# The restart row of a segmented sum: from one SBUF row of 384 columns to PSUM rows of 192

**Profile.** The page is one execution under the profiler, slowest core; times in us unless marked ns, Lnnn a source line. Parts: engine busy times, 40 slices in busy tenths (PEclk is TensorE's granted clock), DMA queues, the critical chain, the costliest instruction groups (busy, mean ns, idle before and its releaser), DMA issues.

```text
span 497.2 us, 5119 instructions
## 1 busy us (share of the span) xinstructions
PE 385.7 (78%) x1500; PEld 217.3 (44%) x1500; DVE 403.8 (81%) x484; ACT 337.9 (68%) x601; POOL 367.0 (74%) x288
## 2 busy tenths in 40 slices
PE   4999899785989659987877699886646775665984
PEld 1336667552545235553443355543323442332653
DVE  2441555459989999799899989999999989889865
ACT  1124453488678867676898868896986696798281
POOL 3005660068889889699989999989889999997911
PEclk9999999798899788997887899987997797798798
DMA  8770000093000136100003550000056100000000
GB/s 317 184 162 1 1 2 2 4 343 165 1 1 1 62 131 255 63 1 4 1 0 128 189 192 1 8 20 0 1 191 237 80 1 25 1 1 0 0 25 24
DMA packets 11611, 35.10 MB, mean 71 GB/s; under 512 B 2384, under 2 KB 6272, under 8 KB 11360
## 3 DMA queue, kind: packets, MB, share of 16 engines
q1 hardware_dynamic: 11184, 33.99, 20.0%
q10 hardware_dynamic: 400, 0.79, 0.5%
HBM read 33.40 MB, written 1.38 MB: 70 GB/s over the span
## 4 chain that ended last, share of the span: by engine, by line
PE 28%; DVE 26%; POOL 25%; issue 14%; ACT 6%; DMA 1%; DVEq 0%; POOLq 0%; ACTq 0%
PE PS L609 18%; DVE PS L1361 12%; POOL big L481 11%; POOL big L487 9%; PE PS L860 5%; DVE big L1376 3%; PE PS L759 2%; DVE big L1370 2%; ACT PS L1047 1%; DVE PS L1367 1%; DVE big L1460 1%; DMA bc<-in_cw_dram 1%; POOL big L525 1%; ACT big L1056 1%; DVE big L1322 1%
## 5 line engine op out<-in xcount | busy, mean ns | idle before, releaser
L860 PE MATMUL PS<-big,eighth 128*128 128x384 f32 x384 | 163.8, 563 | 61.5 <-POOL big L487 60.3
L481 POOL TENSOR_TENSOR big<-big,bc 128x768 f32<-128x768 f32 x96 | 174.6, 1831 | 2.8 <-DMA bc<-bc_rows 2.7
L1361 DVE TENSOR_TENSOR_SCAN PS<-PS,big 128x768 f32<-128x768 f32 x96 | 168.5, 1755 | 7.8 <-ACT PS L1047 5.6
L860 PEld LDWEIGHTS PS<-big,eighth 128*128 128x128 f32 x384 | 79.9, 218 | 131.4 <-POOL big L487 79.8
L1047 ACT ACTIVATE PS<-big,Aneg 128x384 f32<-128x384 f32 x192 | 103.8, 573 | 40.1 <-DVE big L1376 26.3
L487 POOL TENSOR_TENSOR big<-big,bc 128x768 f32<-128x768 f32 x60 | 108.7, 1812 | 27.9 <-DVE big L1370 27.6
L1056 ACT ACTIVATE big<-big,guard,Ahalf 128x380 f32<-128x380 f32 x192 | 122.3, 690 | 0.0
L1370 DVE SCALAR_TENSOR_TENSOR big<-big,PS 128x768 f32<-128x768 f32 x60 | 57.0, 950 | 5.4
L446 POOL TENSOR_TENSOR big<-bc,cst_sb 96x1536 f32<-96x1536 f32 x8 | 22.0, 2752 | 42.6 <-ACT bc L957 32.3
L609 PE MATMUL PS<-big 128*64 128x34 f32 (+3 forms) x400 | 40.6, 278 | 1.5 <-ACT big L1190 1.5
L609 PE MATMUL PS<-big,w_in_sb 96*128 96x384 f32 x96 | 37.2, 528 | 1.5 <-DVE big L1322 0.8
(11 more groups left out here) (165 smaller groups left out, 472.4 us busy)
## 6 DMA issues: line engine op xcount, KB each, us to landing
bc<-bc_rows SPq DMA_DIRECT2D x32, 768.0 KB, 4.1
bc<-in_x_cols_dram SPq DMA_DIRECT2D x3, 512.0 KB, 6.7
bc<-in_x_cols_dram SPq DMA_DIRECT2D x1, 1536.0 KB, 9.0
big<-in_f_in_dram SPq DMA_DIRECT2D x1, 768.0 KB, 11.4
out_dram<-h SPq DMA_DIRECT2D x4, 192.0 KB, 2.0
bc<-in_cw_dram ACTq DMA_DIRECT2D x1, 576.0 KB, 5.8
h<-in_bo_dram SPq DMA_DIRECT2D x3, 192.0 KB, 15.4
w_in_sb<-in_w_in_dram SPq DMA_DIRECT2D x1, 576.0 KB, 15.1
```

The lines of the kernel that those rows point to most:

```text
L481: P.tensor_tensor(pair(vR[:, g % VRING]), part(du, q, m).unsqueeze(1).broadcast_to([128, PAIR, QT]), rows_of(g, 0), ALU.mult).then_inc(sem ...
L860: ins = pe.matmul(y_sum, eighth[:, :], vR[:, g % VRING, QT * e:QT * (e + 1)], start=False, stop=True, skip_group_check=True)
L1361: V.tensor_tensor_scan(h_, h_, vR[:, g % VRING], 0.0, ALU.mult, ALU.add).then_inc(sem("scan_done"), 1)
```

**Starting point.**

| | before |
|---|---|
| median of 3 runs | 499.66 us (499.45 to 500.16) |
| profiled execution, its own time | 499.07 us |
| its span | 497.2 us |
| VectorE (DVE) busy | 403.8 us (81%) |
| GpSimd (POOL) busy | 367.0 us (74%) |
| TensorE (PE) busy | 385.7 us (78%) |
| ScalarE (ACT) busy | 337.9 us (68%) |
| chain that ended last | PE 28%, DVE 26%, POOL 25%, issue 14%, ACT 6% |
| 104 to 450 us: DVE busy, POOL busy | 323.0 us, 314.5 us of 346 |
| `sum_later` scan, shortest, median, longest | 0.931, 1.931, 2.895 us |

**Computes.**

```python
def _selective_scan(u, delta, A, B, C, D):
    dA = jnp.einsum('bld,dn->bldn', delta, A)
    dB_u = jnp.einsum('bld,bld,bln->bldn', delta, u, B)
    dA_shift = jnp.concatenate([dA[:, 1:], jnp.zeros_like(dA[:, :1])], axis=1)
    dA_cumsum = jnp.exp(jnp.cumsum(dA_shift[:, ::-1], axis=1)[:, ::-1])
    xs = jnp.cumsum(dB_u * dA_cumsum, axis=1) / (dA_cumsum + 1e-12)
    y = jnp.einsum('bldn,bln->bld', xs, C)
    return y + u * D
...
x_dbl = xc @ W_x
delta, Bm, Cm = jnp.split(x_dbl, [DT_RANK, DT_RANK + N], axis=-1)
delta = jax.nn.softplus(delta @ W_dt + b_dt)
y = _selective_scan(xc, delta, A, Bm, Cm, D_param)
```

**Modification.**

`keep` shrinks from 384 to 192 columns (two sequences). Before the step loop VectorE copies it into unused columns of the second bank of each of the two state sets, and ScalarE's first `decay` waits for these copies. Each `sum_later` is two scans of 192 columns; the first of the kernel reads `keep` in SBUF, the other eleven read the PSUM copy in the set that the current step's scan has just used. The copies are placed behind VectorE's last `add_bo` in program order, and wait for the last `aoT_sb`, since bank 4 holds attention outputs until then.

```diff
--- before.py
+++ after.py
@@ -58,6 +58,7 @@
 SCORES0_AT = 2
 STEP = CT * QT
 PW = PAIR * QT
+HALF = QT // 2
 
 
 
@@ -209,7 +210,7 @@
 
         h = sb("h", [128, NQ * NTL, D])
         bc = sb("bc", [128, BLOCK, PAIR, 2, QT])
-        keep = sb("keep", [128, QT])
+        keep = sb("keep", [128, HALF])
         SLOTS, RINGS = 0, 10 * STEP
         MIX = RINGS + (VRING + GRING) * PW
         REST = MIX + STEP + NTL * D + 3 * QT
@@ -300,6 +301,10 @@
 
         def state_of(g, e):
             return states(g)[:, QT * e:QT * (e + 1)]
+
+        def kept(s):
+
+            return bank(2 + 2 * s)[:, PW - 512:PW - 512 + HALF]
 
         def place(g):
 
@@ -1203,6 +1208,7 @@
             for g in range(FIRST_STEP, 0):
                 beside(g)
             act.wait_ge(sem("edges_set"), 1)
+            act.wait_ge(sem("keep_set"), 1)
             decay(0)
             guarded = 0
             for g in range(LAST_STEP):
@@ -1230,7 +1236,7 @@
             V.memset(magic[:, 0:1], MAGIC)
             V.memset(magic[:, 1:2], -MAGIC)
             link(V.memset(keep[:, :], 1.0))
-            link(V.memset(keep[:, :].rearrange("p (b l) -> p b l", b=QB)[:, :, L - 1:L], 0.0))
+            link(V.memset(keep[:, :].rearrange("p (b l) -> p b l", l=L)[:, :, L - 1:L], 0.0))
             link(V.memset(wsum[:, :], 0.0))
             dve.wait_ge(sem("ld_v"), 16 * LOADS["v"])
             av = Aneg[:, :, :].rearrange("p n m -> p (n m)")
@@ -1348,10 +1354,12 @@
                 V.scalar_tensor_tensor(part(u, q, j), part(du, q, j), 1.0, job_bank("cv", q, j)[:, 0:QT],
                                        ALU.add, ALU.mult).then_inc(sem("left_cv"), 1)
 
-            def sum_later(q, m):
+            def sum_later(q, m, keeping):
                 job_left(dve, "dt", q, m)
-                V.tensor_tensor_scan(part(later, q, m)[:, ::-1], keep[:, ::-1], part(delta, q, m)[:, ::-1],
-                                     0.0, ALU.mult, ALU.add).then_inc(sem("later_ready"), 1)
+                for c in range(0, QT, HALF):
+                    ins = V.tensor_tensor_scan(part(later, q, m)[:, c:c + HALF][:, ::-1], keeping[:, ::-1],
+                                               part(delta, q, m)[:, c:c + HALF][:, ::-1], 0.0, ALU.mult, ALU.add)
+                ins.then_inc(sem("later_ready"), 1)
 
 
             def scan(g):
@@ -1476,7 +1484,7 @@
 
                 for m in range(CT):
                     for q in due("later%d" % m, g):
-                        sum_later(q, m)
+                        sum_later(q, m, kept(g % 2))
 
             def after(g):
 
@@ -1555,7 +1563,12 @@
                     conv(0, 1)
                 if i == 8:
                     V.memset(gR.rearrange("p s (r l) -> p (s r) l", l=L)[:, :, L - 1:L], 1.0).then_inc(sem("edges_set"), 1)
-                    sum_later(0, 0)
+                    sum_later(0, 0, keep[:, :])
+            dve.wait_ge(sem("aoT_sb"), PAIRS)
+            for s in range(2):
+                ins = V.tensor_copy(kept(s), keep[:, :])
+            ins.then_inc(sem("keep_set"), 1)
+            dve.wait_ge(sem("keep_set"), 1)
             for g in range(FIRST_STEP, 0):
                 amid(g)
                 after(g)
```

**Estimate beforehand.** The prediction took VectorE to set the pace from the recurrence's first step to about 450 us, with GpSimd nearly as full. Its sum was 499.66 - 6.4 + 2.2 = 495.5 us, range 492.8 to 498.5.

**Outcome.** New time over old: 0.9898, so faster.

The changed kernel took 494.47 us in the median of four runs (491.14 to 495.39) against 499.56 us for the kernel before (499.38 to 500.16, four runs): a ratio of 0.9898, 95% interval 0.9868 to 0.9928. That is 5.1 us less, where 4.2 us less had been forecast. The runs of the changed kernel spread over 4 to 5 us each time, so the size of the gain is known only to some 1.5 us each way.

The account below looks back on a forecast made before the run.

Parts of the forecast that it names:

- The scan's excess is a wait for GpSimd: Delta sums: 1.71 us per 384-column scan, against 0.88 at the state scan's rate; the rest is waiting for GpSimd's multiplies.
- Two halves cost about 1.0 us: Delta sums in the recurrence: two PSUM half scans take about 1.0 us together; eleven sums relieve VectorE of 8.5 us.
- Three quarters of the relief reach the end: Recurrence: GpSimd is nearly as full as VectorE, so of VectorE's 8.5 us only 6.4 us come off the kernel time.
- The late start: Start of the recurrence: ScalarE's first decay waits for VectorE's two copies, delaying the first guard: +2.2 us, once.
- The strongest way to the other side: Recurrence: GpSimd holds it, only 1 us of saving comes through, late start stays whole: 500.9 us; chance of slower 0.08.

**Why the prediction was right, and where it was not.**

The main cause of the faster kernel is that the eleven sums of delta inside the recurrence no longer have two operands in SBUF, and so no longer wait for GpSimd's multiplies. With the multiplier row put back in SBUF, and nothing else changed, the kernel took 502.73 us where the changed kernel beside it took 495.08 us and the kernel before 498.61 us.

- **The scan's excess is a wait for GpSimd: right.** The forecast read this from one scan that ended 0.81 us after GpSimd's multiplies. In the trace before, all eleven sums inside the recurrence end 0.81 or 0.82 us after some GpSimd instruction does, whether they take 0.93 or 2.90 us. This is the longest (GpSimd ended at 179.65 us, the scan at 180.47 us):

```profile
177.02 2.63 POOL L463 TENSOR_TENSOR big<-big 128x1152 f32<-128x1152 f32 x1
```

```profile
177.57 2.90 DVE L1353 TENSOR_TENSOR_SCAN big<-keep,big 128x384 f32<-128x384 f32 x1
```

  With the row in PSUM all 22 half scans took 525 to 531 ns, whatever GpSimd did. With the row in SBUF, halves took 525 to 2208 ns. The Trainium skill has a rule for this (SBUF — State Buffer, section Who interferes with whom): a VectorE instruction with two SBUF inputs contends with a GpSimd instruction that reads SBUF, while one with at most one SBUF input, outside the two-port modes, does not, and issue order decides which of the two waits. By that rule these scans had to wait before wherever GpSimd's instruction had gone first, and must not after, and the traces agree: 0.93 to 2.90 us for each sum before, 0.97 or 0.98 us for each pair after.
- **Two halves cost about 1.0 us: right.** They cost 0.98 us. The eleven sums went from 19.5 to 10.7 us, so VectorE was relieved of 8.8 us, where 8.5 had been forecast.
- **Three quarters of the relief reach the end, 6.4 us: somewhat more reached the recurrence, and some was lost behind it.** From step 0 to step 69 the changed kernel's lag of 2.5 us turned into a lead of 5.5 us, 8.0 us in all, or nine tenths of 8.8. GpSimd gains with VectorE: at one such step its next multiply stood idle 0.32 us instead of 1.74, and two of its multiplies that had themselves waited for a scan took 1.83 us instead of 2.47. Then, between steps 88 and 91, 1.8 us were lost again. There ScalarE waits for TensorE's transposes of the quantized input, and TensorE comes to them late. The stretches just ahead of those transposes, before and after (from and to, length, busy us and instructions of PE, PEld, DVE, ACT and POOL, granted clock, DMA share, GB/s):

```profile
433.50:435.70 2.20, 2.20 (x7) 1.22 (x6) 2.10 (x2) 1.77 (x4) 2.20 (x2) 0.76 0.00 0
```

```profile
428.10:431.30 3.20, 3.20 (x6) 1.55 (x5) 3.10 (x3) 1.72 (x3) 3.20 (x3) 0.50 0.01 3
```

  Before, the clock had risen to a mean of 0.76 of 2.4 GHz in that stretch; after, it stood at 0.50, 1.2 GHz, over the whole of it, and TensorE was busy without a gap in both (in the 4 us ahead of either stretch it was busy about half the time, 2.0 and 2.1 us). The same five matmuls ahead of the transposes took 3.41 us instead of 2.26, and the six transposes 1.11 us instead of 0.82:

```profile
433.57 2.26 PE L860 MATMUL PS<-big,eighth 128*128 128x384 f32 x5
435.67 0.82 PE L816 MATMUL PS<-cst_sb,big 128*96 128x128 f32 x6
```

```profile
428.12 3.41 PE L865 MATMUL PS<-big,eighth 128*128 128x384 f32 x5
431.32 1.11 PE L821 MATMUL PS<-cst_sb,big 128*96 128x128 f32 x6
```

  ScalarE's wait ahead of the copies of these transposes was 2.48 us instead of 1.09:

```profile
436.36 1.04 ACT L1076 ACTIVATE big<-PS,magic 96x512 bf16<-96x512 f32 x2 [1.09 <-PE PS L816]
```

```profile
432.31 1.04 ACT L1081 ACTIVATE big<-PS,magic 96x512 bf16<-96x512 f32 x2 [2.48 <-PE PS L821]
```

  The next decay and VectorE's scan of step 89 follow that wait: 5.56 us from scan to scan against 4.18. The changed kernel with its copies made earlier shows the same loss (1.7 us over these steps, ScalarE's wait 2.36 us); the two kernels that keep the late start and read the row in SBUF lose 0.2 and 0.4 us, with waits of 1.27 and 1.11 us. No run isolates the loss, and what set the clock there is not shown. From step 0 to the last step 6.1 us of the relief are left (8.0 less 1.9). That this is near the forecast's 6.4 is luck: the forecast took its missing quarter to be GpSimd's fullness, and did not have this wait.
- **The late start costs 2.2 us: its size at the start was right, its price at the end is not one number.** The first guard came 2.2 us later, the arrival of the input apart. The copies and their wait added to the kernel before, alone, made it 1.3 us slower (499.87 against 498.61 us, interval 0.1 to 2.1 us). The changed kernel with the copies made while VectorE was idle took 491.21 us, 3.9 us less than 495.08. The forecast carried 2.2 us "once, on VectorE's path" straight into the sum. That was a simplification, and that 2.2 lies between the two measured prices is in part luck.
- **The strongest way to the other side**, that GpSimd holds the recurrence and lets only 1 us of the relief through, did not come about. It treated VectorE and GpSimd as two separate limits, while the wait cost both: GpSimd's busy time, for the same 288 instructions, fell from 367.0 to 363.9 us.
- **What the forecast left out:** the first sum, ahead of the recurrence, went from 0.96 to 1.76 us, since its halves still read SBUF and the second waited. It was followed by the longer wait for the copies and cost nothing that can be seen.

The sum came out near (495.5 us forecast, 494.47 measured) with the right cause. Its terms were -8.5 us times three quarters and +2.2; the trace of the changed kernel has -8.0 within the recurrence, +2.5 at its start (0.6 of it the input's arrival) and +1.9 between step 69 and the end, which is its span's -3.6 us. The median of the runs fell by 5.1 us, and by 3.5 us when both kernels were run again beside the experiments.

**What to carry to other kernels.**

Look at the spread of an instruction's duration, not only its mean: a VectorE instruction of fixed shape that takes 0.93 us at one time and 2.90 us at another, and ends a constant 0.81 us after a GpSimd instruction, is waiting inside its busy time, and the profile shows no idle time for it. Where GpSimd works throughout, give a VectorE instruction in the steady loop one operand in PSUM if free columns are to be had; splitting such an instruction while both operands stay in SBUF makes it worse, because each part can wait anew (2.9 us here, 502.73 us with halves against 499.87 us with whole scans). Prepare the PSUM constant while its engine is idle, ahead of the first use: here the same two copies, moved, were worth another 3.9 us (491.21 against 495.08 us, from six overlapping runs each).

**What the runs showed of the hardware that was not expected.**

- The wait goes both ways and can alternate. In the run with halves from SBUF, a pair took 2.72 us and the GpSimd multiply between the two 2.05 us instead of 1.81. Eleven pairs sum to 22.5 us, more than the eleven single scans in the trace of the kernel before (19.5 us) or of the same kernel with the late start (20.4 us). Already in the kernel before, two GpSimd multiplies that started behind a scan took 2.47 us.
- A start shifted by 2 us changed the end by 1.3 us in one kernel and by 3.9 us in another. A shift decides which of two instructions goes first, and so how long they wait: with the late start as the only difference, the sum of step 2 took 2.21 us when it began 0.42 us after the start of a GpSimd multiply, and 0.97 us when it began 1.66 us after it.
- The granted clock at which TensorE reached a stage on the critical path differed between the kernels (0.76 against 0.50 in the stretch above), and the same five matmuls took 2.26 and 3.41 us. The lower clock came with the longer wait of ScalarE (2.36 to 2.48 us, against 1.09 to 1.27) in all three traces with the row in PSUM; what set it is not shown.
